# Tower of token attention, recurrent attention and experts: order of first loads, place of three small steps, one more buffer

## What was changed

- The first block: the four weights count on a semaphore each, the six small loads on three. SyncE issues Wq and Wk, then the tokens, then Wv and Wo, and starts the counters behind that. TensorE transposes Wq and Wk, makes q and k, and only then transposes Wv and Wo; VectorE makes `log_diag` ahead of q and k; scores are copied last; the activation tables of Ln and Exp are loaded by hand.
- Token attention: TensorE transposes the repeated denominators (`spread`) ahead of the probabilities of the next pair (`transpose_prob`), and ScalarE copies the spread denominators ahead of the probabilities.
- `w_all` is allocated ahead of the token attention, and its five loads are issued in that block.
- `beta` has a place for each of the 16 pairs; the wait on `tb_ok` is gone, one on `vg_free` is new.
- The inverse roots and the four table rows of the last turn are made in the recurrence, on VectorE, behind the tables of the first four units. There TensorE and ScalarE do the first factors ahead of the first queries.

```diff
             m[name] = sb(tables, name, shape, side="right")
+        held = life.enter_context(ExitStack())
+        m["w_all"] = sb(held, "w_all", [P, KT, NPROJ])
         with ExitStack() as front:
             token_attention(nc, a, m, sem, lambda n, s, d=F32: sb(front, n, s, d))
-        held = life.enter_context(ExitStack())
         m["tab"] = sb(held, "tab", [P, PAIRS, 4, E])
+        for name, shape in (("newton", [P, 4 * H]), ("norm2", [P, 2, 2 * H]), ("rnorm", [P, 2, 2 * H]),
+                            ("sq", [P, 2, 2 * H, D]), ("beta", [P, PAIRS, H])):
+            m[name] = sb(held, name, shape)
         with ExitStack() as front:
...
         block = ctx.enter_context(nc.Block())
-        ld_w, ld_e, ld_x = sem("ld_w"), sem("ld_e"), sem("ld_x")
-        iota_done, masks, mset = sem("iota_done"), sem("masks"), sem("mset")
-        w_tp, w_cp = sem("w_tp"), sem("w_cp")
+        ld_w = [sem(f"ld_w{n}") for n in range(4)]
+        ld_e, ld_bq, ld_bv, ld_x = (sem(n) for n in ("ld_e", "ld_bq", "ld_bv", "ld_x"))
+        masks, w_tp, w_cp = sem("masks"), sem("w_tp"), sem("w_cp")
         emb_ok, q_mm, q_ok, k_ok = (sem(n) for n in ("emb_ok", "q_mm", "q_ok", "k_ok"))
...
         def _(sp):
-            m["start"](sp)
+            def weights(n):
+                w = ("L0_tok_Wq", "L0_tok_Wk", "L0_tok_Wv", "L0_tok_Wo")[n]
+                sp.dma_start(w_nat[:, n], a[w].rearrange("(k p) i -> p k i", p=P)).then_inc(ld_w[n], 16)
+            for n in range(2):
+                weights(n)
             for s in range(2):
...
                 sp.dma_start(tok[s * C:(s + 1) * C], src.partition_broadcast(C)).then_inc(ld_x, 16)
-            for n, w in enumerate(("L0_tok_Wq", "L0_tok_Wk", "L0_tok_Wv", "L0_tok_Wo")):
-                sp.dma_start(w_nat[:, n], a[w].rearrange("(k p) i -> p k i", p=P)).then_inc(ld_w, 16)
+            for n in range(2, 4):
+                weights(n)
+            m["start"](sp)
...
             act.dma_start(emb_bc[:], a["L0_tok_emb_b"].rearrange("(k p) -> p k", p=P), allow_slow_non_contiguous=True).then_inc(ld_e, 16)
-            act.dma_start(bqk[:, 0], a["L0_tok_bq"].rearrange("(k p) -> p k", p=P), allow_slow_non_contiguous=True).then_inc(ld_e, 16)
-            act.dma_start(bqk[:, 1], a["L0_tok_bk"].rearrange("(k p) -> p k", p=P), allow_slow_non_contiguous=True).then_inc(ld_e, 16)
-            act.dma_start(bv_b[:], bcast_rows(a["L0_tok_bv"])).then_inc(ld_e, 16)
-            act.dma_start(bo_b[:], bcast_rows(a["L0_tok_bo"])).then_inc(ld_e, 16)
-            for n in range(4):
+            act.dma_start(bqk[:, 0], a["L0_tok_bq"].rearrange("(k p) -> p k", p=P), allow_slow_non_contiguous=True).then_inc(ld_bq, 16)
+            act.dma_start(bqk[:, 1], a["L0_tok_bk"].rearrange("(k p) -> p k", p=P), allow_slow_non_contiguous=True).then_inc(ld_bq, 16)
+            act.dma_start(bv_b[:], bcast_rows(a["L0_tok_bv"])).then_inc(ld_bv, 16)
+            act.dma_start(bo_b[:], bcast_rows(a["L0_tok_bo"])).then_inc(ld_bv, 16)
+            nc.scalar.preload_act_table(ACT.Ln)
+            def copy_weights(n):
                 act.wait_ge(w_tp, START + n + 1)
                 nc.scalar.copy(w_t[:, n], ps[n][:].rearrange("p (k o) -> p k o", k=KT)).then_inc(w_cp, 1)
+            for n in range(2):
+                copy_weights(n)
             act.wait_ge(c1_ok, START + 1)
             nc.scalar.activation(cnt1[:], cnt1[:], ACT.Ln).then_inc(ln_ok, 1)
-            for k in range(KT):
-                act.wait_ge(s_mm, START + k + 1)
-                nc.scalar.copy(score[:, k * GB:(k + 1) * GB], ps[2 + k][:].rearrange("p (h c) -> p h c", c=C))
+            for n in range(2, 4):
+                copy_weights(n)
+            act.wait_ge(ln_ok, START + 1)
+            nc.scalar.preload_act_table(ACT.Exp)
...
                 nc.scalar.copy(logc[:, k * PAIRS // 2:(k + 1) * PAIRS // 2], ps[6 + k][:].rearrange("p (r c) -> p r c", c=C))
+            for k in range(KT):
+                act.wait_ge(s_mm, START + k + 1)
+                nc.scalar.copy(score[:, k * GB:(k + 1) * GB], ps[k][:].rearrange("p (h c) -> p h c", c=C))
...
             nc.vector.tensor_scalar(cnt1[:], cnt[:], 1.0, None, ALU.max).then_inc(c1_ok, 1)
-            nc.vector.tensor_scalar(absent[:], cnt[:], 1.0, 0.0, ALU.subtract, ALU.min)
+            ch.link(nc.vector.tensor_scalar(absent[:], cnt[:], 1.0, 0.0, ALU.subtract, ALU.min))
+            dve.wait_ge(ln_ok, START + 1)
+            ch.link(nc.vector.scalar_tensor_tensor(cnt1[:], absent[:], BIG, cnt1[:], ALU.mult, ALU.add))
+            nc.vector.tensor_tensor(log_diag[:], ident64[:].unsqueeze(1).broadcast_to([P, PAIRS, C]),
+                                    cnt1[:].unsqueeze(2).broadcast_to([P, PAIRS, C]), ALU.mult).then_inc(c_dg, 1)
+            dve.wait_ge(ld_bq, START + 32)
             dve.wait_ge(q_mm, START + 1)
...
             for k in range(KT):
-                last = nc.vector.tensor_tensor(k_heads[:, k], k_t[:, k].unsqueeze(1).broadcast_to([P, GB, C]),
-                                               col_head[:].unsqueeze(2).broadcast_to([P, GB, C]), ALU.mult)
-            last.then_inc(k_ok, 1)
-            dve.wait_ge(ln_ok, START + 1)
-            ch.link(nc.vector.scalar_tensor_tensor(cnt1[:], absent[:], BIG, cnt1[:], ALU.mult, ALU.add))
-            nc.vector.tensor_tensor(log_diag[:], ident64[:].unsqueeze(1).broadcast_to([P, PAIRS, C]),
-                                    cnt1[:].unsqueeze(2).broadcast_to([P, PAIRS, C]), ALU.mult).then_inc(c_dg, 1)
+                nc.vector.tensor_tensor(k_heads[:, k], k_t[:, k].unsqueeze(1).broadcast_to([P, GB, C]),
+                                        col_head[:].unsqueeze(2).broadcast_to([P, GB, C]), ALU.mult).then_inc(k_ok, 1)
+            dve.wait_ge(ld_bv, START + 32)
             dve.wait_ge(e_tp, START + 1)
...
         def _(pe):
-            pe.wait_ge(masks, START + 1)
-            for n in range(4):
-                pe.wait_ge(ld_w, START + 16 * 4)
+            def transpose_weights(n):
+                pe.wait_ge(ld_w[n], START + 16)
                 for ki in range(KT):
...
                 last.then_inc(w_tp, 1)
+            pe.wait_ge(masks, START + 1)
+            for n in range(2):
+                transpose_weights(n)
             pe.wait_ge(emb_ok, START + 1)
-            pe.wait_ge(w_cp, START + 4)
+            pe.wait_ge(w_cp, START + 2)
             for ko in range(KT):
...
             last.then_inc(q_mm, 1)
+            for n in range(2, 4):
+                transpose_weights(n)
+            pe.wait_ge(c_dg, START + 1)
+            for k in range(2):
+                nc.tensor.matmul(ps[6 + k][:], same_half[:],
+                                 log_diag[:, k * PAIRS // 2:(k + 1) * PAIRS // 2].rearrange("p r c -> p (r c)"),
+                                 start=True, stop=True).then_inc(c_mm, 1)
+            pe.wait_ge(q_ok, START + 1)
+            for k in range(KT):
+                pe.wait_ge(k_ok, START + k + 1)
+                nc.tensor.matmul(ps[k][:], q_t[:, k], k_heads[:, k].rearrange("p h c -> p (h c)"),
+                                 start=True, stop=True).then_inc(s_mm, 1)
+            pe.wait_ge(w_cp, START + 3)
             for ki in range(KT):
...
             last.then_inc(e_tp, 1)
-            pe.wait_ge(q_ok, START + 1)
-            pe.wait_ge(k_ok, START + 1)
-            for k in range(KT):
-                nc.tensor.matmul(ps[2 + k][:], q_t[:, k], k_heads[:, k].rearrange("p h c -> p (h c)"),
-                                 start=True, stop=True).then_inc(s_mm, 1)
-            pe.wait_ge(c_dg, START + 1)
-            for k in range(2):
-                nc.tensor.matmul(ps[6 + k][:], same_half[:],
-                                 log_diag[:, k * PAIRS // 2:(k + 1) * PAIRS // 2].rearrange("p r c -> p (r c)"),
-                                 start=True, stop=True).then_inc(c_mm, 1)
...
+        ld_a = sem("ld_a")
+        m["ld_a"] = ld_a
         @block.sync
...
             m["start"](sp)
+            w_all = m["w_all"]
+            for n, w in enumerate(("L0_attn_Wq", "L0_attn_Wk", "L0_attn_Wv", "L0_attn_Wg")):
+                sp.dma_start(w_all[:, :, n * E:(n + 1) * E], a[w].rearrange("(k p) o -> p k o", p=P)).then_inc(ld_a, 16)
+            sp.dma_start(w_all[:, :, 4 * E:], a["L0_attn_Wbeta"].rearrange("(k p) o -> p k o", p=P)).then_inc(ld_a, 16)
...
             def work(p0, p1, p2, p3):
+                if p2:
+                    copy_spread(*p2)
                 if p1:
                     copy_prob(*p1)
-                if p2:
-                    copy_spread(*p2)
                 if p0:
...
                     project(*p2)
+                if p1:
+                    spread(*p1)
                 if p0:
                     transpose_prob(*p0)
-                if p1:
-                    spread(*p1)
...
                                         ps_vg[s][:, 0:E].rearrange("p (h d) -> p h d", d=D),
```

(92 more changed lines are left out.)

## The program it belongs to

```python
# layer 0, tok: E = 256, C = 64 classes, H = 16 heads of d = 16
emb = emb_W.T[input_seq] + emb_b
q, k, v = ((emb @ W.T + b).reshape(b, s, H, d) for W, b in ((Wq, bq), (Wk, bk), (Wv, bv)))
probs = softmax(einsum('bqhd,bkhd->bhqk', q, k) / sqrt(d))
y = einsum('bhqk,bkhd->bqhd', probs, v).reshape(b, s, e) @ Wo.T + bo + emb
h = (y - y.mean((1, 2))) / sqrt(y.var((1, 2)) + EPS)
# layer 0, attn, on x = layernorm(h): a recurrence over the 128 positions
q, k = l2norm((x @ Wq).reshape(...)), l2norm((x @ Wk).reshape(...))   # rows of length 16
v, beta = x @ Wv, sigmoid(x @ Wbeta)
state = state * (1 - beta * k k^T) + beta * (v k^T);  out_t = state q
h = h + (layernorm(out) * ln_g + ln_b) * silu(x @ Wg) @ Wout
h = h + ffn(layernorm(h))
```

## Baseline

| what | value |
|---|---|
| time, median of 3 runs (lowest to highest) | 904.01 us (898.59 to 905.11) |
| the profiled execution: its time, its span | 905.7 us, 904.0 us |
| busy share of the span: PE, DVE, POOL, ACT | 80%, 68%, 50%, 39% |
| mean granted clock of TensorE | 0.902 |
| first block (loads, scores, counts) | 0 to 29.93 us |
| attention of the 16 pairs | 30.48 to 119.1 us |
| `recurrent_inputs` | 119.4 to 218.9 us |
| last load of `w_all`: TensorE's wait for it; the second class row ready on VectorE | ends at 127.64 us; at 126.56 us |
| `recurrence` | from 219.26 us, GpSimd's 128 read-outs 2.366 us each |

### Its profile

How to read it: one execution, slowest core, us unless ns; L and a number is a source line. 1 busy time by engine, 2 the same in 40 slices (tenths; PEclk the granted TensorE clock), 3 DMA queues, 4 the chain that set the end, 5 groups by cost and what they waited for, 6 DMA issues and landing times. The chain is left out here.

```text
span 904.0 us, 20491 instructions
## 1 busy us (share of the span) xinstructions
PE 719.5 (80%) x7708; PEld 484.6 (54%) x7708; DVE 615.3 (68%) x913; ACT 355.3 (39%) x562; POOL 452.9 (50%) x257
## 2 busy tenths in 40 slices
PE   3566758895999999999999999986899679867644
PEld 2354534443777777777777777755676423322221
DVE  1688847777899999999999999983676501100004
ACT  2456523442544545455454545433456221010100
POOL 1588700000799999999999999991221000000000
PEclk9789869987899999999999999996999879877875
DMA  4000010000001010000000000004900579999936
GB/s 107 1 1 0 0 49 0 0 0 14 6 12 34 13 36 12 12 12 12 12 9 9 12 12 12 14 13 152 348 26 2 208 282 410 417 416 416 402 121 209
DMA packets 48892, 86.34 MB, mean 96 GB/s; under 512 B 5233, under 2 KB 32433, under 8 KB 48849
## 3 DMA queue, kind: packets, MB, share of 16 engines
q1 hardware_dynamic: 43248, 81.23, 24.3%
q10 hardware_dynamic: 5600, 4.53, 1.6%
HBM read 76.31 MB, written 9.44 MB: 95 GB/s over the span
## 5 line engine op out<-in xcount | busy, mean ns | idle before, releaser
L859 POOL TENSOR_TENSOR read<-state,q_pos 128x1024 f32<-128x1024 f32 x128 | 300.4, 2366 | 28.0 <-DVE state L968 21.7
L968 DVE TENSOR_TENSOR_SCAN state<-fac,ps_up 128x1024 f32<-128x1024 f32 x128 | 290.0, 2277 | 13.0 <-ACT fac L903 12.6
L903 ACT ACTIVATE fac<-ps_xf 128x1016 f32<-128x1016 f32 x128 | 130.3, 1018 | 174.7 <-PE ps_xf L998 163.7
L998 PE MATMUL ps_xf<-hot,xtab 64*128 64x128 f32 x2048 | 149.0, 285 | 9.9 <-ACT fac L903 9.9
L998 PEld LDWEIGHTS ps_xf<-hot,xtab 64*128 64x128 f32 x2048 | 126.3, 189 | 56.4 <-ACT fac L903 45.2
L998 PE MATMUL ps_up<-hot,utab 64*128 64x128 f32 x2048 | 140.7, 277 | 18.2 <-DVE state L968 16.8
L998 PEld LDWEIGHTS ps_up<-hot,utab 64*128 64x128 f32 x2048 | 127.1, 190 | 23.7 <-issue 16.0
L868 POOL TENSOR_TENSOR utab<-tab 128x1024 f32 (+1 forms) x32 | 64.5, 2014 | 106.5 <-SPq L85 106.5
L1041 PE MATMUL ps_o<-read,sel 128*32 128x256 f32 x1024 | 82.7, 395 | 3.7 <-POOL read L859 3.7
L1582 DVE COPY h_t<-ps_ht 128x512 f32<-128x512 f32 x16 | 10.4, 687 | 78.1 <-PE ps_ht L1610 78.1
L958 DVE TENSOR_TENSOR xtab<-tab,ps_k 128x1024 f32<-128x1024 f32 x64 | 59.5, 929 | 1.5 <-PE ps_k L990 1.5
(11 more groups left out here) (203 smaller groups left out, 979.6 us busy)
## 6 DMA issues: line engine op xcount, KB each, us to landing
w_sb<-in_L_ffn_w SPq DMA_DIRECT2D x32, 2048.0 KB, 19.5
rec_out<-osb SPq DMA_DIRECT2D x128, 32.0 KB, 1.5
ao<-rec_out SPq DMA_DIRECT2D x8, 512.0 KB, 4.0
out_dram<-res ACTq DMA_DIRECT2D x8, 512.0 KB, 2.8
tok<-in_x SPq DMA_DIRECT2D x2, 512.0 KB, 7.6
exp_out<-eo SPq DMA_DIRECT2D x8, 128.0 KB
oq<-exp_out SPq DMA_DIRECT2D x2, 512.0 KB, 4.2
w_nat<-in_L_tok_Wq SPq DMA_DIRECT2D x1, 256.0 KB, 9.0
```

Source lines behind the costliest of these rows:

```text
L859: nc.gpsimd.tensor_tensor(read[n % 2][:], state[n % 4][:].rearrange("p (b i t) -> p b i t", b=2, i=IB), q_pos[x.s][:, :, x.k].unsqueeze(2) ...
L903: nc.scalar.activation(fac[n % 2][:].rearrange("p (n t) -> p n t", t=T)[:, :, 1:], ps_x[:].rearrange("p (n t) -> p n t", t=T)[:, :, 1:], A ...
L968: nc.vector.tensor_tensor_scan(state[n % 4][:], fac[n % 2][:], ps_u[n % 2][:], 0.0, ALU.mult, ALU.add)\
L998: last = nc.tensor.matmul(dst[:, b * 512 + col * T:b * 512 + (col + 1) * T], stationary[rows], pos[rows], start=True, stop=True)
```

## Forecast, written ahead of the run

Each touched stage ends with all engines together, so its gain passes on whole if later stages keep pace; gains of 5, 3.5, 1, 10.5 and 4.5 us gave 904 - 24.5, about 880 us, range 871 to 889.

## On the chip

Run time went down by 1.2%.

The changed kernel took 890.46 us (median of 4 runs, 890.04 to 892.55) against 903.65 us for the kernel before in the same comparison: a ratio of 0.9876, 95% interval 0.985 to 0.9901. It is 13.2 us faster, where 24 us were forecast, and lies outside the range of 871 to 889.

A forecast was written before the change was run, and what follows sets the result against it.

The forecast's parts named there:

- Turns: In recurrent_inputs: freed of the wait for ScalarE, VectorE's 8.8 us of work sets a turn; seven turns at -1.5, -10.5 us.
- First block: Start of kernel: with only Wq and Wk awaited, VectorE's chain runs from the tokens' landing; pairs begin near 25.5, -5 us.
- Pairs: Token attention: both swaps remove VectorE's 0.48 us wait for spread denominators in every other pair; about -3.5 us.
- Early weights: Early loads of w_all end a wait of TensorE that outlasts the rows by 1 us: -1 us.
- Last roots: Start of recurrence: VectorE's 5.3 us of roots and rows move into its idle 4.43 us before the first scan: -4.5 us.
- The strongest way to the other side: Pairs lose 1.5 us each to transpositions awaiting denominators, turns stay 10.45 us at TensorE's lower clock: 917.5 us; slower, chance 0.02.

## Afterwards

### Why the prediction was wrong

The direction was right, and so was where the gain would come from; the sum was almost twice too large. The main cause of the 13.2 us gained is that ScalarE no longer waits for the last table rows of a turn (two pairs of sequences) in the making of the recurrence's inputs (`recurrent_inputs`): a looped turn takes 9.84 us in place of 10.45, and this block of 8 turns takes 5.1 us less from its first square to its last norms. With that wait put back, in place of VectorE's waits on its own last table rows, the kernel took 894.9 us in place of 890.46, with turns of 10.53 us. Next come the start of the recurrence, 4.6 us to the second scan; the recurrence's weights, loaded one block earlier, and the attention of the 16 pairs, 1.4 us each; and the first block (loads, scores, counts), 0.8 us. The main cause of the miss is two terms of the sum that were too large, by 5.4 us (turns) and 4.2 us (first block).

- **Turns, forecast 10.5 us, measured 5.1: mis-sized.** The step said that a turn, freed of the wait, would be set by VectorE's own work. It is: VectorE waits for no other engine in a turn. But the step put that work at 8.8 us by adding up operations, and left out what the loop itself costs VectorE, which before had lain under the wait for ScalarE. With the wait gone it came to light: 0.74 us of gap where the loop goes round, and table rows that start 0.09 to 0.15 us later after one another than where turns are written out. So a looped turn gained 0.6 us in place of the 1.5 forecast, while the last turn, written out in both kernels, did gain 1.5 (9.48 to 7.98 us); against that, the way from the first square to the first norms grew from 7.78 to 8.55 us. With VectorE's turns written out, and nothing else changed, a turn fell from 9.84 to 8.64 us and the kernel to 882.77 us; without the two waits on its own table rows as well, the turn fell to 8.36 us, and the kernel took 881.27 us, too near to 882.77 to be told apart by the time alone. The forecast of 8.8 us was about right for turns written out, and wrong for a loop.
- **First block, forecast 5 us, measured 0.8: the landing of the tokens was mis-sized.** The step saw that the tokens now come behind two weights, and that VectorE's chain begins with them, but took them to land early enough for the pairs to begin at 25.5 us. As the pairs began 14.1 us behind VectorE's first step on the tokens (the one-hot), that would have needed tokens by about 11.4 us. They took 11.2 us from issue to landing in place of 7.6, so the one-hot began at 15.57 us, almost 3 us later than before (12.71), and q and k, ready at 14.75, lay waiting for counts and logarithm. With the tokens issued first, all else as changed, the one-hot began at 9.56 us, the pairs at 26.05, and the kernel took 886.06 us: 3.6 of the 4.2 us. The change made the short chain early and the long one late. The first block varies a little too: in five other profiles with the same first block the pairs began at 28.58 to 29.45 us, against 29.69.
- **Pairs, forecast 3.5 us, measured 1.4 at most: the wait went, the time did not.** The step took a wait of VectorE for the spread denominators, read as 0.48 us in every other pair, for the cost. It stood in 8 of the 16 pairs, but not in turn, and came to 6.4 us. After the change it stands in 3 and comes to 2.1 us, so 4.3 us of waiting went. But VectorE's 16 copies of row statistics, which beside GpSimd end only when its running addition ends (below), took 9.7 us in place of 7.5: that is about half of what was freed. With both swaps undone (ScalarE's and TensorE's two steps in their old order) the kernel took 890.19 us in place of 890.46, and the pairs 87.63 us in place of 87.53. What shortened the block of pairs by 1.4 us is not settled; TensorE's granted clock differs in its first pairs from trace to trace.
- **Early weights, forecast 1 us, measured 1.4: right.** TensorE's wait for the last of them, 4.83 us that ended at 127.64 before, is gone from the trace; no run undid this part alone.
- **Last roots, forecast 4.5 us, measured 4.2 to the first scan: right in size, not in its parts.** The step gave the whole gain to the roots and rows of the last turn, which move into VectorE's idle time. With them put back into the block before, the first scan came 2.3 us later, not 4.5, as VectorE then waited 2.32 us for TensorE. The rest came with doing the first factors ahead of the first queries, which shortened the way from the block's start to the first scan from 9.06 to 6.96 us and which the step gave no price. That the two add up to about the forecast is in part luck; what the moved roots save with the old order was not run.
- **The strongest way to the other side** (transpositions that wait for denominators, 1.5 us a pair, and TensorE at its lower clock in the turns) did not come about: the granted clock from 128 us to the recurrence was 0.99 after, 0.90 before.

### What to carry to other kernels

Before a freed engine's work is added up to a new period, look at what lay hidden under the wait: here the gap where VectorE's loop goes round showed only when ScalarE's wait was gone, and with the later starts of the looped rows it then took 1.2 of the 1.8 us a turn that the freed wait was worth. When loads are put in order of use, order them by the length of the chain behind each, not by who uses them first: here the tokens' chain was the longer, and issuing the weights first took back most of what a semaphore for each weight gave. And a wait that has gone from the trace proves no gain: here 4.3 us of one wait went over the pairs, and with the swaps that took it away undone the kernel took the same time.

### What the runs showed of the hardware

**A loop's price on VectorE.** Looped and written out, the same turn of 23 operations differs by 1.2 us: 0.7 where the loop goes round, 0.5 in the starts of the four table rows. The code gives these rows addresses and waited-for counts in registers when looped, which may be why; no run parts the two. The Trainium skill, "Advanced Engine Details and Errata", section Control Flow Timing, lists a compare-and-branch at about 108 ns. The trace's 0.7 us at the loop's end is several times that, so most of it is something else; the traces don't part it further.

**A copy that waits for GpSimd.** In the pairs, VectorE's copy of six row statistics takes 0.17 us where GpSimd is idle, and beside a GpSimd addition, mostly its half sum, it lasts until that ends. In the changed kernel's timeline the sum ends at 100.62 us and the copy, of 128 x 6 elements, at 100.64:

```profile
99.34 1.28 POOL L441 TENSOR_TENSOR half<-prob 128x512 f32<-128x512 f32 x1 [0.96 <-ACT prob L508]
...
99.50 1.14 DVE L488 COPY stats<-bn 128x6 f32 x1 [0.17 <-DVE bn L487]
...
112.66 0.17 DVE L488 COPY stats<-bn 128x6 f32<-128x6 f32 x1
```

The Trainium skill, "SBUF — State Buffer", section "SBUF: two separate sides", says that one pair of ports is an exclusive lock between GpSimd and those VectorE operations that use a two-port mode (or have two inputs in SBUF, against a GpSimd operation that reads SBUF): whichever starts first holds it for the whole instruction, and the other is blocked. The trace agrees for this copy, with 1.14 us against 0.17 us. So a busy share of VectorE counts such waiting as work, and 74.48 us of busy time in the block of pairs after, against 72.60 before, is no sign of more work: the copies alone took 2.2 us more.

**Landing follows the order of issue.** On SyncE's queue a weight of 256 KB landed 3.1 us after its issue when it went first, and 8.5 us after it when it went behind the tokens; these took 11.2 us behind two weights and 7.0 us ahead of them.
